# A two-layer image tower: first layer in blocks of ten and six images instead of eight and eight, biases as a contraction row, all masked keys on VectorE

**Trace summary.** One profiled execution on the slowest core, in us unless ns is written; L12 is line 12 of the kernel. 1 busy time (PEld: TensorE's weight loads), 2 busy tenths in 40 slices (PEclk: granted clock), 3 DMA queues, 4 the chain that ended last, 5 costly groups with the idle time before them and its releaser, 6 DMA issues.

```text
span 303.1 us, 6662 instructions
## 1 busy us (share of the span) xinstructions
PE 284.0 (94%) x2668; PEld 255.6 (84%) x2668; DVE 209.9 (69%) x474; ACT 167.8 (55%) x332; POOL 65.5 (22%) x69
## 2 busy tenths in 40 slices
PE   8799999989999999999999999989998999999991
PEld 5797987868788889999999999788887878898991
DVE  2594568788867495893624836748897998476985
ACT  1367874347877367374857550841476548716420
POOL 0365802150230210400000000304116045010401
PEclk9999999988999999999999999999999999999997
DMA  6990003000301103114030402202000000000001
GB/s 208 363 333 1 2 3 107 0 0 2 117 34 45 63 1 94 66 16 168 2 104 12 137 37 80 58 4 58 2 0 2 0 2 1 2 2 0 2 26 32
DMA packets 6926, 16.59 MB, mean 55 GB/s; under 512 B 1165, under 2 KB 3889, under 8 KB 6897
## 3 DMA queue, kind: packets, MB, share of 16 engines
q1 hardware_dynamic: 5840, 15.05, 15.3%
q10 hardware_dynamic: 1056, 1.13, 1.4%
HBM read 15.29 MB, written 0.88 MB: 53 GB/s over the span
## 4 chain that ended last, share of the span: by engine, by line
PE 75%; DVE 13%; issue 5%; ACT 5%; POOL 1%; POOLq 0%; DVEq 0%; ACTq 0%
PE R L555 7%; PE R L556 6%; PE R L557 6%; PE G L562 5%; PE G L566 4%; PE G L564 4%; PE G L563 4%; PE G L565 4%; PE R L714 4%; PE R L680 4%; PE G L650 4%; PE G L630 3%; PE G L662 2%; PE G L544 2%; PE R L695 2%
## 5 line engine op out<-in xcount | busy, mean ns | idle before, releaser
L1015 ACT ACTIVATE hid_tmp<-G,hcols_sb 128x288 f32<-128x288 f32 x84 | 37.1, 494 | 33.6 <-PE G L566 25.1
L555 PE MATMUL R<-w_parts,hid_hi 128*96 128x192 f32 x216 | 54.7, 253 | 0.1
L556 PE MATMUL R<-w_parts,hid_hi 128*96 128x192 f32 x216 | 54.4, 252 | 0.0
L557 PE MATMUL R<-w_parts,hid_lo 128*96 128x192 f32 x216 | 54.3, 252 | 0.0
L1525 POOL TENSOR_TENSOR rs<-shifted_var,mhalf 96x2 f32<-96x2 f32 (+2 forms) x24 | 17.6, 733 | 149.0 <-DVE shifted_var L1143 148.9
L1296 DVE TENSOR_TENSOR hid_lo<-hid_tmp,hid_hi 128x576 fp32r<-128x576 f32 x33 | 25.1, 771 | 16.8 <-ACT hid_hi L1027 16.8
L555 PEld LDWEIGHTS R<-w_parts,hid_hi 128*96 128x96 f32 x216 | 34.8, 161 | 0.7 <-issue 0.7
L557 PEld LDWEIGHTS R<-w_parts,hid_lo 128*96 128x96 f32 x216 | 34.9, 162 | 0.0
L556 PEld LDWEIGHTS R<-w_parts,hid_hi 128*96 128x96 f32 x216 | 34.9, 162 | 0.0
L1027 ACT ACTIVATE hid_hi<-hid_tmp 128x576 fp32r<-128x576 f32 x33 | 22.6, 685 | 3.1 <-PE R L557 2.1
L1302 DVE TENSOR_TENSOR w_parts<-raw_w,w_parts 128x768 fp32r<-128x768 f32 (+1 forms) x24 | 19.8, 851 | 5.9 <-ACT w_parts L1044 5.8
(11 more groups left out here) (181 smaller groups left out, 716.7 us busy)
## 6 DMA issues: line engine op xcount, KB each, us to landing
raw_w<-in_ew SPq DMA_DIRECT2D x4, 768.0 KB, 4.3
raw_w<-in_ew SPq DMA_DIRECT2D x4, 576.0 KB, 4.6
keys<-in_x SPq DMA_DIRECT2D x3, 288.0 KB, 5.2
keys<-in_x SPq DMA_DIRECT2D x1, 864.0 KB, 10.5
raw_w<-in_mw SPq DMA_DIRECT2D x1, 768.0 KB, 14.8
raw_w<-in_fw SPq DMA_DIRECT2D x1, 768.0 KB, 4.7
brows_sb<-in_brows SPq DMA_DIRECT2D x1, 675.5 KB, 12.3
values<-in_conv_w ACTq DMA_DIRECT2D x2, 288.0 KB, 4.6
```

Source lines behind the costliest of these rows:

```text
L555: mm(o, w[0], m[0], start=start, stop=False)
L556: mm(o, w[0], m[1], start=False, stop=False)
L557: return mm(o, w[1], m[0], start=False, stop=stop)
L1015: out_of(turn, A(tmp[:, u, :], gbanks(turn, 128, BLOCK)[:, u, :], ACT.Gelu, bias=hcols_sb[:, bias, 2 * i + u:2 * i + u + 1]))
```

**Old kernel.**

- median of 3 runs: 304.72 us (304.33 to 305.46)
- the profiled execution's own time, and its span: 304.99 us, 303.1 us
- granted TensorE clock, mean: 0.987 of full
- TensorE products busy: 284.0 us (94%), 2668 instructions
- VectorE busy: 209.9 us (69%), 474 instructions
- ScalarE busy: 167.8 us (55%), 332 instructions
- GpSimd busy: 65.5 us (22%), 69 instructions
- chain that ended last: TensorE 75%, VectorE 13%, "issue" 5%, ScalarE 5%, GpSimd 1%
- HBM read, written: 15.29 MB, 0.88 MB

**Task.**

```python
h = tok(x)                                     # 16x16 patches @ conv_w + conv_b + position rows
# layer 0, attention 0: 12 heads of 16, weights from 1 + A + A*A/2
h = LN(h + poly_attention(h) @ w_proj + b_proj)
# layer 0, block: attention 1, dense MLP, then four experts of which each token takes two
x = h + softmax_attention(LN(h)) @ out_w.T + out_b
x = x + gelu(x @ mlp_w1 + mlp_b1) @ mlp_w2 + mlp_b2
xm = LN(x)
h = LN(h + x + sum_e comb[e] * (gelu(xm @ exp_w1[e] + exp_b1[e]) @ exp_w2[e] + exp_b2[e]))
# layer 1, attention 2: one head of 192
h = LN(h + softmax(Q @ K.T / sqrt(192)) @ V)
# layer 1, block: attention 3 and an MLP; for the second 8 images each is a sum of three
# branches with 192, 96 and 64 kept channels, weighted by gumbel_weights
h = LN(h + x + attention_branches(LN(x)) ...)
```

**Modification.** The first layer (patches, attentions 0 and 1, M, the experts) uses blocks of ten and six images, 360 tokens in three tiles of 120 and 216 in two of 108. The second layer keeps eight and eight in tiles of 96. So the tokens are laid out anew between the layers: the rows of H go to HBM, as before for the values of attention 2, and now come back as RB in tiles of 96 too. The output projections' biases become a 97th row of the weights, against a row of ones in the turned output; GpSimd's sums `RB = H + bias` before attentions 0 to 3 are gone, and VectorE adds H itself. All masked keys are made by VectorE. The gain and shift of the scaled "x" pieces are applied once, by ScalarE; VectorE copies the upper part from that and subtracts. The weights of the three branches are applied to the sums of "s", not to the hidden layer. The first patches are loaded in chunks over k. The four orders and the `IDLE` list are new; the counts in `IDLE` add up to 52 instead of 66.

```diff
-TILE = 96
-TILES = TOKENS // TILE
-BLOCK = TOKENS // 2
-BTILES = TILES // 2
+TILE, TILES = 120, 6
+BTILES = 3
+PLACED = [(10, 6), (8, 8)]
+LENGTH = [tuple(n * SEQ for n in images) for images in PLACED]
+NT = [(3, 2), (3, 3)]
+HEIGHT = [tuple(LENGTH[_l][_b] // NT[_l][_b] for _b in range(2)) for _l in range(2)]
-POOL_PAIR = 3
...
 # TensorE, patches
-                    for k in range(PATCH_K):
-                        if b == 0:
-                            last = mm(g[:, t, :], xp_sb[:, b, t, k, :], conv_sb[:, k, :],
+                    for i, (lo, hi) in enumerate(CHUNKS):
+                        pe.wait_ge(loaded[f"conv_w{i}"], 16)
+                        pe.wait_ge(loaded[f"x0_{i}"], 16)
+                        for k in range(lo, hi):
+                            for t in range(BTILES):
+                                last = mm(g[:, t, :], xp0_sb[:, k, t * rows:(t + 1) * rows], conv_sb[:, k, :],
+                    for t in range(NT[0][1]):
+                        for k in range(PATCH_K):
                             last = mm_split(g[:, t, :], [p[:, t, k, :] for p in patch_parts],
                                             [p[:, k, :] for p in conv_parts], k == 0, k == PATCH_K - 1)
...
 # TensorE, project_out
-                for t in range(BTILES):
-                    at = b * BLOCK + t * TILE
+                for t in range(tiles):
+                    at = bc(l, b).start + t * rows
                     for k in range(2):
-                        last = mm(g[:, t, :], OT[:, k, at:at + TILE], w[:, k, 0:DIM], start=(k == 0), stop=(k == 1))
+                        n = HALF + 1 - k
+                        last = mm(g[:, t, :], with_ones[0:n, k, at:at + rows], w[0:n, k, 0:DIM], start=(k == 0), stop=(k == 1))
...
 # TensorE, second ("s")
-                for t in range(BTILES):
+                for t in range(tiles):
...
-                        last = mm_split(R_slots[0:TILE, at:at + width], [p[:, k, t * TILE:(t + 1) * TILE] for p in src],
+                        last = mm_split(R_slots[0:rows, at:at + width], [p[:, k, t * rows:(t + 1) * rows] for p in src],
...
 # SyncE
+                sp.dma_start(of(RB, 1, b), in_tiles(h_dram, 1, b)).then_inc(rows_loaded[b], 16)
...
 # VectorE, spread_keys
-                for t in range(POOL_PAIR):
-                    v.tensor_tensor(KB[:, :, b * BPAIRS + t, :, :], pair_keys(b, t), head_mask, ALU.mult).then_inc(kb_dve, 1)
+                for t in range(pairs_of(a, b)):
+                    v.tensor_tensor(KB[:, :, first_pair(a, b) + t, :, :], pair_keys(a, b, t), head_mask, ALU.mult).then_inc(kb_dve, 1)
...
 # VectorE, lower_part
-                if (k, b) in BOTH_X:
-                    for a in (1, 0):
-                        v.tensor_scalar(whole[:, a, :], g[:, a, :], gcol(gain, a), gcol(shift, a), ALU.mult,
-                                        ALU.add).then_inc(xs_sum, 1)
+                for a, rows in ((0, slice(0, 128)), (1, slice(REST, 128))):
+                    if k in GAINS:
+                        dve.wait_ge(xs_whole, 2 * SCALED_X.index((k, b)) + a + 1)
+                        link(v.tensor_copy(upper[rows, a, :], whole[rows, a, :]))
+                    v.tensor_tensor(lower if a == 0 else upper[0:REST, 1, :], src[rows, a, :], upper[rows, a, :].bitcast(F32),
+                                    ALU.subtract).then_inc(xs_lo, 1)
...
 # GpSimd
-                if stage == "A0":
-                    ins = add(H, row("A0_bp", TILE, BTILES))
-                elif stage == "A1":
-                    ins = add(H, row("A1_bp", TILE, BTILES))
-                elif stage == "A2":
-                    ins = add(H, row("A2_bv", TILE, BTILES))
-                elif stage == "A3":
-                    ins = add(H, row("A3_bp", TILE, BTILES) if b == 0 else small(0))
-            def spread_keys(a, b):
-                wait_emptied(pool, ("k", a, b))
-                g.tensor_tensor(KB[:, :, b * BPAIRS + POOL_PAIR, :, :], pair_keys(b, POOL_PAIR), head_mask,
-                                ALU.mult).then_inc(kb_pool, 1)
```

More of the change, by code:

```diff
@@ L66, with _of_x, _of_attention, _of_norm @@
 MHA = {0: 0, 1: 1, 3: 2}
+def _of_x(k):
+    return int(k >= 5)
+def _of_attention(a):
+    return int(a >= 2)
+def _of_norm(norm):
+    return int(norm in ("c", "n2", "d"))
+def _of_round(rnd):
+    return int(rnd in ("F", "V1", "V2"))
+def _tiles_to(kinds):
+    ends, at = {}, 0
+    for name, n in kinds:
+        at += n
+        ends[name] = at
+    return ends
 ROUNDS = ["M", "E0", "E1", "E2", "E3", "F"]
@@ L178 @@
 SPLIT_X = [p[1:] for p in ORDER if p[0] == "x" and p[1] != X_OF[2]]
-BOTH_X = [x for x in SPLIT_X if x[0] in (1, 3, 5, 6)]
+SCALED_X = [x for x in SPLIT_X if x[0] in (1, 3, 5, 6)]
+PLAIN_X = [x for x in SPLIT_X if x[0] in (0, 2)]
 SPLIT_A = [0, 1, 3]
@@ L202, in _emptying @@
         return 0 if piece[1:] in SPLIT_X else 1
-    if kind in ("k", "q", "vt", "h"):
+    if kind in ("k", "q", "vt", "h", "ct"):
         return 2
@@ L208, in _emptying @@
         return GROUP
-    return 1 if kind in ("c", "p", "gate", "ct", "cb", "s2", "t2", "z2") else None
+    return 1 if kind in ("c", "p", "gate", "cb", "s2", "t2", "z2") else None
 GAINS = {1: (("ln1_g", "ln1_b"),) * 2, 3: (("ln2_g", "ln2_b"),) * 2,
@@ L228 @@
 HIDDEN_NO, SECOND_NO, VALUES_NO = _numbered("h"), _numbered("s"), _numbered("v")
+READS_FIRST = {}
+for _p in ORDER:
+    if _p[0] in ("k", "q", "vt"):
+        READS_FIRST.setdefault(_p[1:], _p[0])
 NORMS = {"a": 2, "ln2": 1, "b": 1, "c": 2, "n2": 1, "d": 1}
@@ L284, in tower @@
         qkv_sb = {a: qkv_at[a % 2] for a in range(4)}
-        proj_sb = {a: sb(f"proj{a}_sb", [HALF, 2, DIM]) for a in range(4)}
-        proj3s_sb = sb("proj3s_sb", [HALF, 2, DIM])
+        proj_sb = {a: sb(f"proj{a}_sb", [HALF + 1, 2, DIM]) for a in range(4)}
+        proj3s_sb = proj_sb[0]
         raw = [sb("raw_w1", [128, 2, HIDDEN]), sb("raw_w2", [128, HK, DIM])]
@@ L453, in pair_no, with first_pair, pairs_of, second_half @@
         def pair_no(a, b, t):
-            return (2 * MHA[a] + b) * BPAIRS + t
+            return MHA[a] * PAIRS + first_pair(a, b) + t
+        def first_pair(a, b):
+            return b * BPAIRS[_of_attention(a)][0]
+        def pairs_of(a, b):
+            return BPAIRS[_of_attention(a)][b]
+        def second_half(a, b):
+            return pairs_of(a, b) // 2
         def wait_hid_free(eng, rnd, b):
@@ L460, in wait_hid_free @@
             if before:
-                eng.wait_ge(rfull, BTILES * (SECOND_NO["s", before[-1][1], before[-1][2]] + 1))
+                eng.wait_ge(rfull, SECOND_END["s", before[-1][1], before[-1][2]])
         def halved(w, half):
@@ L598, in tokens_to_channels @@
                     wait_emptied(pe, ("c", b))
-                g = gbanks(turn, 128, BLOCK)
-                for t in range(BTILES):
+                l = _of_x(k)
+                n, rows = NT[l][b], HEIGHT[l][b]
+                g = gbanks(turn, 128, LENGTH[l][b])
+                for t in range(n):
                     if k == 2 and t == 0:
                         pe.wait_ge(summed, PLAIN_NO["p", 1, b] + 1)
-                    elif k == 2 and t == 2:
+                    elif k == 2 and t == n - 1:
                         wait_emptied(pe, ("p", 1, b))
@@ L606, in tokens_to_channels @@
                         first = NORMED_FIRST[{1: "a", 3: "ln2", 4: "b", 5: "c", 6: "n2"}[k], b]
-                        pe.wait_ge(normed, first - BTILES + t + 1)
-                    rows = src[:, b * BTILES + t, :]
-                    tr(g[:, 0, t * TILE:(t + 1) * TILE], rows[:, 0:128], ident[0:TILE, 0:TILE])
-                    last = tr(g[:, 1, t * TILE:(t + 1) * TILE], rows[:, REST:DIM], ident[0:TILE, 0:TILE])
+                        pe.wait_ge(normed, first + t + 1)
+                    tokens = src[0:rows, b * BTILES + t, :]
+                    tr(g[:, 0, t * rows:(t + 1) * rows], tokens[:, 0:128], ident[0:rows, 0:rows])
+                    last = tr(g[:, 1, t * rows:(t + 1) * rows], tokens[:, REST:DIM], ident[0:rows, 0:rows])
                 last.then_inc(full, 1)
@@ L623, in project @@
                         pe.wait_ge(qs_lo, 2 * SPLIT_A.index(a) + 2)
-                g = gbanks((n, a, b), HALF, BLOCK)
+                tokens = bc(_of_attention(a), b)
+                g = gbanks((n, a, b), HALF, tokens.stop - tokens.start)
                 at = {"q": 0, "k": DIM, "vt": 2 * DIM}[n]
@@ L643, in project_out @@
                 pe.wait_ge(loaded[f"proj{a}"], 16)
+                if (a, b) == (0, 0):
+                    pe.wait_ge(bias_row, 1)
                 claim(turn)
                 wait_emptied(pe, ("z2", b) if a == 2 else ("O", a, b))
-                g = gslots(turn, TILE, BTILES)
-                for t in range(BTILES):
-                    at = b * BLOCK + t * TILE
+                l = _of_attention(a)
+                g = gtiles(turn, l, b)
+                tiles, rows = NT[l][b], HEIGHT[l][b]
+                for t in range(tiles):
```

(195 more changed lines are left out.)

451 lines of the change are left out of this document (221 added, 230 removed), and 176 rows, old and new, of tables (IDLE, ORDER, POOL_ORDER, SCALAR_ORDER).

**Estimate beforehand.** TensorE was taken as the bound, with VectorE close behind in the first attention stages. 304.7 us less 11 gained, plus 1 for wider tiles and 2 lost in attention, gave about 297; predicted 296.5 us, range 291 to 302.

**Outcome.** The edit cost 3.0% of the run time.

| | before | changed |
|---|---|---|
| median | 304.92 us (304.33 to 305.46, 4 runs) | 314.28 us (312.32 to 315.55, 4 runs) |
| ratio | | 1.0302, 95% interval 1.0244 to 1.0359: slower |
| profiled span | 303.1 us | 312.2 us |
| mean granted clock | 0.987 | 0.969 |
| TensorE products busy | 284.0 us, 2668 | 280.4 us, 2507 |

The medians of this document are those of the faster of two states in which a kernel can run; one execution of the last experiment (321.55 us) was in the slower one and is left out.

The account below looks back on a forecast made before the run.

Parts of the forecast that it names:

- put the loads at nothing: The only load priced, the second layer's rows coming back through HBM, should hide behind the scores; no time in the sum.
- TensorE sets the pace where the change acts: From 140 to 160 us TensorE is busy without a gap, with VectorE at 9.5 us of 20.
- 3 us of gain in the patch product and projections against 2 us of loss in attention: Gains of 1.6 us in the second block's patch product and 1.4 us in two projections; attention stages lose 2 us net.
- 90 split products less, at 0.09 us each: 8.0 us: In rounds M and E0 to E3, 90 split matmuls fall away at 0.09 us each, gaining 8.0 us.
- 1 us for wider tiles: On TensorE, 120 instead of 96 stationary columns may take back about 1 us, an estimate.
- The patch product loses 1.6 us, two output projections 1.4 us: The second block's patch product loses 18 split matmuls, 1.6 us; two output projections lose a tile each, 1.4 us.
- The products over hidden channels keep their total columns: On TensorE, products over hidden channels keep their total columns, so no gain or loss was counted for them.
- Six more masks, 7.2 us on a nearly full engine, net loss 2 us: In attention, VectorE makes six more masked keys at 1.2 us each, 7.2 us; the stages' net loss is 2 us.
- the mitigation: GpSimd loses masks and eight residual sums, and with them stalls like a two-column operation of 1.49 us; not sized separately.
- The opposing case: VectorE limits attention, masks and serial copies exposed (about 9 us), uneven blocks open 4 us waits: 307 us; slower given 0.07.

Follow-up runs that it names:

- the last experiment: The changed kernel with two of three split products in the second products moving only 144 of 192 channels; 318.29 us, ratio to before 1.0418.

**Why the prediction was wrong.**

The prediction said 296.5 us, 8 us faster. The kernel became 9.4 us slower (314.28 against 304.92 us, ratio 1.030, 1.024 to 1.036). Two of its steps failed: it put the loads at nothing, and it priced the products that are lost as if the others, made wider, kept their cost.

The largest single cause of the loss that a run shows is the first. The bias row makes the four projection weights 97 rows high, and a transfer of 97 rows runs at 25 GB/s, as one DMA engine does. The loads behind it, the dense MLP's weights above all, come nearly 11 us late (31.9 instead of 21.1 us), ScalarE's order has their cast ahead of the first attention weights, and TensorE goes idle and then runs part of the next stretch at a lower clock (0.60 granted from 34 to 42 us). Loading the same rows as 96 and 1 brought the changed kernel from 314.3 to 309.3 us; giving the kernel before nothing but a 97th row cost it 11.5 us (316.65 us). With the rows split, the changed kernel is still 4.2 us slower than before and 12.8 us above the forecast.

Point by point:

- **"TensorE sets the pace where the change acts."** True for the experts, and the reason why it misled. Ahead of the experts, where the prediction had 3 us of gain in the patch product and projections against 2 us of loss in attention, 10.2 us were lost: TensorE's products stood still for 16.3 us instead of 6.8, and the mean granted clock there was 0.94 instead of 0.98. A change of tile shape also changes the shape of every transfer. The diff showed this: `HALF + 1` in four loads.
- **"90 split products less, at 0.09 us each: 8.0 us."** This is the mis-sized term. A round (the dense MLP or one expert) has one second product in each block, which takes the hidden layer back to 192 channels; it is made of 54 split products for three tiles and of 36 for two. The products lost are real (450 instead of 540), but the rest are not at 0.09 us. Their distance goes with the number of stationary token columns: 0.089 us at 96 columns, 0.095 to 0.097 at 108, 0.106 at 120. One round takes 54 x 0.106 + 36 x 0.096 = 9.2 us instead of 108 x 0.0892 = 9.6 us; five rounds gain 2.3 us, not 8.0. Narrowing the stationary operand of two products in three to 96 columns, with the same number of products, shortened the stretch from the dense MLP's second product to expert 3's by 3.1 us; narrowing the moving operand from 192 to 144 columns left the distance at 0.106 us. The rows behind the prediction had the sign: from 140 to 160 us the loads of the stationary operand were busy 19.57 of 20 us. The sum allowed 1 us for wider tiles; it was 5.7 us.
- **"The patch product loses 1.6 us, two output projections 1.4 us."** Near enough. Summed from start to start, the second block's patch product took 3.6 instead of 4.9 us, and the two attentions' projections 6.73 instead of 8.15 us.
- **"The products over hidden channels keep their total columns."** So they do, and still cost more: 360 and 216 columns start 0.165 and 0.112 us apart, 0.277 together, where twice 288 take 0.267. The 360 cost in proportion to the 288. The 216 do not: with 96 stationary columns, in the attention projections, they start 0.100 us apart, with the 128 of the hidden layer 0.112. That is 0.3 us for each round of 30 pairs; summed from start to start, the four experts' hidden products took 34.6 instead of 33.0 us.
- **What then happened in the experts.** From expert 0 to expert 3's last second product the same pieces took 85.6 instead of 87.1 us. The second products gave 2.2 us and the hidden ones took 1.6. TensorE stood still for 2.2 instead of 1.3 us, in waits for normalised or added rows of up to 0.9 us. Small filling products, 6 instead of 12, gave 1.4 us, and smaller pieces the rest. No run undid the waits alone.
- **"Six more masks, 7.2 us on a nearly full engine, net loss 2 us."** The direction of the mitigation was right, the loss was not there. The 1.2 us for a mask was the mean of sixteen masks of 1.04 to 1.11 us and two of 2.28 and 2.49 us that ran beside GpSimd; in the changed kernel each takes 1.05 us, and all masks together 3.0 us more than before. The kernel before with all masks on VectorE took 305.3 against 305.2 us (ratio 1.0007, 0.9992 to 1.0023).
- **The opposing case** (307 us by VectorE and uneven blocks) named a wrong main cause and was still 7 us short. Without the 97-row transfers the kernel is at 309.3 us, and whether VectorE's later results, as that case has it, make the rest is not shown.

What is not settled: with the split transfers 4.2 us of the loss remain. 5.3 us are lost ahead of expert 0, 1.5 us come back in the experts, and 0.5 us go behind them. Some of the 5.3 us go with the larger first block: VectorE waits 2.7 us for the position rows, and TensorE 4.1 us for the first sum behind the patch product, 1.9 us before. The one attempt to mend that, those rows ahead of the last patch weights, made it 315.6 us, since now TensorE waited 7.0 us for patch weights. An arrangement of loads that suits ten images may exist; none was found. Other waits for VectorE in the attention stages are longer too (0.9 and 0.9 us for attention outputs, 1.3 us for normalised rows, 0.9 us for a projected one, where each was at most 0.3 us before). VectorE's new work, the new orders and the fewer filling products (52 instead of 66) could each be behind these; no run tried them.

**What to carry to other kernels.**

Before pricing fewer instructions, ask which of a product's two operands sets its distance to the next: with 192 moving columns and 96 to 120 stationary ones it was the stationary, and fewer, wider tiles gained 2.3 us where 8.0 were forecast. Look at the row count of every transfer that a layout change touches; 97 rows in one transfer ran at 25 GB/s where the other loads ran mostly at 230 to 390; a second transfer for the odd row cost 0.3 to 0.6 us of issue. An opening that waits for loads is a stage with its own budget, and idle time there was paid twice, by the wait and by the half clock behind it (6.9 us of it behind a wait of 2.5 us). A mean duration can be that of two outliers; look at the least and the median before multiplying it.

**What the runs showed of the hardware that was not expected.**

- A 97-row transfer of 149 KB runs at 25 GB/s. Behind two such transfers the issue of the next load on the same queue takes 8.1 and 7.5 us (9.8 and 8.0 us in the kernel before with a 97th row), the first of them while the other loads still move 306 GB/s. With 96 + 1 rows the issue of both parts takes 1.08 us and that of the next load 0.35 us.
- Split products with 192 moving columns start 0.089, 0.095 to 0.097 and 0.106 us apart with 96, 108 and 120 stationary columns, 0.7 ns for a column. The Trainium skill, "TensorE: Matmul & The Clock Gate", section "LDWEIGHTS (loading the stationary operand)", has the load grow with its columns and not with its rows, by 1/1.2 ns a column; the direction agrees, the slope measured here is smaller.
- With 120 stationary and 144 moving columns the granted clock fell from full (2.4 GHz) to half (1.2 GHz) at 154.5 us and stayed there for 13.7 us, with TensorE's products busy 13.70 of 13.70 us. In the changed kernel, with 192 moving columns, the same stretch stands at 1.00. But the kernel with split transfers and earlier position rows, 192 moving columns too, was at half from 158.8 to 162.3 us, busy 3.50 of 3.50 us. So narrower products are not needed for it; which property of the stretch did it was not isolated.
